# Five adapter tables free of the start-up staging, tile 0 conditioned ahead of tile 1, and a shared bank for the turned quantised tile

## Chip, cores and metric

The kernel runs on the eight cores of one Trainium2 chip. The batch of 128 samples is shared out, 16 to a core; every core holds all the weights and works alone, so the time of a run is the device time of its slowest core, in microseconds (us).

## What is computed

The reference, cut to what matters (shapes of one core: 16 samples of 32 tokens by 512 channels):

```python
# a: conditioning, per sample b, over its 32 channels
h = gelu(einsum('bct,bch->bht', x * cmask, W_sess[sid]) + b_sess[sid])
a = (einsum('bht,hs->bst', h, W2) + b2) * tmask
# attention of 32 heads of 16, with rotary positions, and a gated 10-row prefix
q, k, v = split(a @ w_attn.T)
y = softmax(rope(q) rope(k)^T / 4, causal) @ v + gate * softmax(rope(q) ak^T / sqrt(512)) @ av
x = x + y @ w_proj.T
# a per-sample 512x512 table, then a quantised layer
y2 = einsum('bsi,boi->bso', x, weight[adapter_ids])
q = round(y2 / input_scale)
x = x + round((q * input_scale @ (w_ffn * w_scale).T + bias) / output_scale)
```

## The kernel before

**Tiles.** Each core has 16 samples in four tiles of 128 rows (four samples of 32 tokens). Every tile goes through conditioning, the query/key product, the value product, the scores, the prefix, attention, projection, the product with its four samples' own tables ("adapt"), quantisation, the feed-forward product and the output. The order on each engine is written out by hand at the end of each engine's block, and semaphores join the engines. Each function names the step and takes the tile's number t.

**Products in three passes.** A weight is split into a rounded part `_hi` (ScalarE, a copy into float32r) and the rest `_lo` (VectorE or GpSimd, raw minus high); activations likewise (`ath`/`atl`, `yh`/`yl`, `qh`/`ql`). TensorE then runs hi*hi, lo*hi and hi*lo with one accumulator. In `product_in` (line 318) this makes 24 matmuls for queries and keys and 12 for values.

**Start.** SP queues the loads in one order: the session weights, x of tile 0, constants, the query/key weights of chunk 0 (`load_wq(0)`), x of tile 1, chunks 1 to 3, x of tiles 2 and 3, the value weights. After x of tile 3 has landed come `w_proj`, `w_ffn` and the scales. TensorE: `hidden(0)` and `hidden(1)` (L277, x times the session weights), `condition(0)` (L293), `turn_a(0)` (L308, four transposes), `queries_keys(0)`. Between them ScalarE does the gelu (L601) and `at_high` (L605), VectorE `a_out` (L772, which adds the bias column `b2col` and waits for its four small loads), `wq_low` and `at_low`. A tile's `hidden` waits for its x.

**Tables.** The 16 tables of 1 MB each are fetched by GpSimd with indirect DMAs (`fetch_lora`, L1001) into five slots, `n % 5`, but for the last four, which go to `late`, memory that the query/key weights `wqk` hold until the last query/key product. Before the tables come, the slots hold raw weights: 0 to 2 the attention weights `wq_raw`, 3 `wp_raw`, 4 `wf_raw`. So tables 0 to 2 are fetched when the attention weights have been split, table 3 when `w_proj` has been, and table 4 when `w_ffn` has been (`wf_low`, L801), in tile 1. Tables 4 to 8 are then issued together; `adapt(1)` needs 4 to 7, `adapt(2)` needs 8 to 11, `adapt(3)` 12 to 15. Each group also waits for `y2_done` (the slots are read) and `pat_done` of the current tile.

**A tile of the loop (t = 1 to 3)** on TensorE: `scores(t)`, `prefix_scores(t)`, `turn_x(t-1)`, `queries_keys(t+1)`, `values(t)`, `adapt(t-1)` (L481), `attend(t)` (L428), `turn_prefix_weights(t)` (L417), `turn_q(t-1)` (L494), `turn(t+1)` (L379), `turn_values(t)` (L438, L442), `feed_forward(t-1)` (L507), `project(t)` (L457). PSUM has eight banks. `turn_q(t-1)` writes bank B_MIX, where `turn_prefix_weights(t)` has just put its result, and so waits for `pat_kept`, ScalarE's copy out of it (`keep_prefix_weights`, L640). The value product has a bank of its own, B_V, emptied by ScalarE in `keep_v` (L612), four copies of 32 partitions into the block diagonal `vbd`; `attend` waits for the fourth.

## Time and profile before

| | |
|---|---|
| median of 3 runs | 145.96 us (143.43 to 149.35) |
| the profiled execution's own time | 143.49 us |
| its span on the slowest core (core 7) | 141.5 us |
| spans of the eight cores | 135.4 to 141.5 us |
| TensorE busy, core 7 | 123.9 us (88%) |
| VectorE / ScalarE / GpSimd busy | 84.3 / 56.2 / 46.8 us |
| DMA moved | 25.22 MB, mean 178 GB/s |

The span runs from the first to the last instruction of a core; the execution's time is 1.99 us longer, for what lies around it. The busy shares say that TensorE is the engine that matters. They are means over stages with different limits, so the gaps of TensorE, and what ended each, are what is to be read. The granted clock of a core is the mean of TensorE's two levels, 2.4 GHz (1.0) and 1.2 GHz (0.5).

### The profile page before, as it was taken

To read this page: it belongs to the slowest core of one execution; us is meant where nothing else is said; L and a number is where in the kernel's file an instruction comes from. 1 tells how busy PE (TensorE), PEld (TensorE's weight loads), DVE (VectorE), ACT (ScalarE), POOL (GpSimd) and SP (SyncE) were. 2 spreads that over 40 slices of the span, in tenths; PEclk is the share of its full clock that TensorE was granted. 3 is DMA by queue.
4 is the path that set the end of the run, shared out by engine and by line. 5 is a ranking of instruction groups with operands and counts; after the bars stand their busy time and mean duration, and the time that the engine had idled before them with its cause. 6 is when DMAs were issued, how large, how long until landed. Compare 5 with 4: busy or idle time off the path is not lost.

```text
span 141.5 us, 2924 instructions; the slowest of 8 cores (135.4 to 141.5 us)
## 1 busy us (share of the span) xinstructions
PE 123.9 (88%) x1219; PEld 87.2 (62%) x1219; DVE 84.3 (60%) x161; ACT 56.2 (40%) x91; POOL 46.8 (33%) x44
## 2 busy tenths in 40 slices
PE   6948699998999769999979999968999949799980
PEld 2711577354886657886468688724987715686470
DVE  3651870978957571869985378815414963434373
ACT  0361740669813966321556042061721380403110
POOL 7493000076698710013208800281853010012000
PEclk9996558999999999999999999999999999999999
DMA  1879999850099662000001999947999997000102
GB/s 33 235 201 254 319 269 295 276 160 0 5 239 398 257 218 83 5 0 0 0 0 35 364 294 252 415 206 232 324 317 327 283 364 310 7 0 16 60 5 74
DMA packets 8093, 25.22 MB, mean 178 GB/s; under 512 B 2440, under 2 KB 2832, under 8 KB 6032
## 3 DMA queue, kind: packets, MB, share of 16 engines
q0 software_dynamic: 2304, 16.78, 35.3%
q1 hardware_dynamic: 4736, 8.19, 18.8%
q10 hardware_dynamic: 1040, 0.06, 0.5%
q8 instruction: 10, 0.16, 0.5%
q14 instruction: 3, 0.02, 0.1%
...
## 4 chain that ended last, share of the span: by engine, by line
PE 48%; DMA 26%; DVE 8%; ACT 7%; issue 4%; POOL 3%; SPq 2%; POOLq 0%; ACTq 0%
DMA s_lora<-in_w_lora,s_lora_rows 20%; PE ps L318 16%; PE ps L481 10%; DMA s_x<-in_x 5%; PE ps L457 4%; POOL s_lora L1001 3%; PE ps L507 3%; PE ps L428 2%; PE ps L293 2%; PE ps L277 2%; ACT s_vbd L612 1%; PE ps L438 1%; PE ps L352 1%; PE ps L417 1%; DVE s_kbd L817 1%
## 5 line engine op out<-in xcount | busy, mean ns | idle before, releaser
L1001 POOL DMA_INDIRECT s_lora<-in_w_lora,s_lora_rows x12 | 11.8, 983 | 13.5 <-DVE s_wf_lo L801 6.1
L318 PE MATMUL ps<-s_wqk_hi,s_ath 128*128 128x512 f32 x32 | 14.2, 443 | 1.1 <-ACT s_ath L605 0.7
L481 PE MATMUL ps<-s_lora,s_work 128*32 128x512 f32 x96 | 10.9, 595 | 3.3 <-DMA s_lora<-in_w_lora,s_lora_rows 3.3
L612 ACT ACTIVATE s_vbd<-ps 32x512 f32<-32x512 f32 x16 | 9.7, 606 | 9.8 <-PE ps L318 9.6
L318 PE MATMUL ps<-s_wqk_lo,s_ath 128*128 128x512 f32 x32 | 13.5, 422 | 0.0
L318 PE MATMUL ps<-s_wqk_hi,s_atl 128*128 128x512 f32 x32 | 13.5, 422 | 0.0
L985 POOL TENSOR_TENSOR s_pa<-s_pa,s_sma 128x320 f32<-128x320 f32 x4 | 2.9, 737 | 28.3 <-DVE s_sma L856 28.3
L993 POOL TENSOR_TENSOR s_wv_lo<-s_lora,s_wv_hi 128x512 fp32r<-128x512 f32 x4 | 5.0, 1278 | 18.6 <-DVE s_kbd L823 16.9
L817 DVE TENSOR_TENSOR s_kbd<-ps,s_cst 128x512 f32<-128x512 f32 x8 | 5.2, 686 | 7.1 <-PE ps L318 7.1
L481 PEld LDWEIGHTS ps<-s_lora,s_work 128*32 128x32 f32 x96 | 3.2, 109 | 9.5 <-issue 9.5
L318 PEld LDWEIGHTS ps<-s_wqk_hi,s_ath 128*128 128x128 f32 x32 | 6.7, 209 | 3.6 <-issue 1.2
L318 PEld LDWEIGHTS ps<-s_wqk_hi,s_atl 128*128 128x128 f32 x32 | 6.6, 206 | 1.8 <-DVE s_atl L777 0.2
L318 PEld LDWEIGHTS ps<-s_wqk_lo,s_ath 128*128 128x128 f32 x32 | 6.7, 210 | 1.4
L981 POOL TENSOR_TENSOR s_kbd<-s_kbd 128x512 f32<-128x512 f32 x3 | 5.3, 1781 | 4.9 <-DVE s_kbd L819 4.9
L885 DVE TENSOR_TENSOR s_x<-s_x,ps 128x512 f32<-128x512 f32 (+1 forms) x5 | 2.9, 581 | 6.6 <-PE ps L457 6.6
L277 PE MATMUL ps<-s_x,s_wbd 64*128 64x512 f32 x16 | 4.5, 641 | 2.3 <-DMA s_x<-in_x 2.3
L640 ACT ACTIVATE s_paT<-ps 80x512 f32<-80x512 f32 x4 | 2.4, 592 | 10.5 <-PE ps L417 10.5
L318 PE MATMUL ps<-s_wv_hi,s_ath 128*128 128x512 f32 x16 | 6.5, 405 | 0.0
L862 DVE STREAM_TRANSPOSE s_pT<-s_pr 128x512 f32<-128x512 f32 x8 | 5.5, 701 | 1.3 <-ACT s_pr L631 1.3
L318 PE MATMUL ps<-s_wv_hi,s_atl 128*128 128x512 f32 x16 | 6.3, 393 | 0.0
L318 PE MATMUL ps<-s_wv_lo,s_ath 128*128 128x512 f32 x16 | 6.2, 389 | 0.0
L892 DVE TENSOR_SCALAR s_o_odd<-ps,s_sc 128x256 f32<-128x256 f32 (+1 forms) x3 | 1.7, 573 | 7.5 <-PE ps L481 7.5
...
## 6 DMA issues: line engine op xcount, KB each, us to landing
...
s_lora<-in_w_qkv SPq DMA_DIRECT2D x1, 1024.0 KB, 14.0
...
```

The costliest lines, as they stand in the source:

```text
L277: m = pe.matmul(ps[:, B_H[t][j], :], wbd[r, t, :, :].rearrange("p a h -> p (a h)"), x1[r, t, :], start=True, stop=True)
L318: m = pe.matmul(ps[:, third, :], (ath, atl)[a][:, t, c, :], w, start=(c == 0 and n == 0), stop=(c == KC - 1 and n == 2))
L457: m = pe.matmul(ps[:, PROJ[k], columns(t, k)], (yh, yl)[a][:, c, :], wp[b][:, c, columns(t, k)], start=(n == 0 and c == 0), stop=(n == 2 a ...
L481: m = pe.matmul(ps[rows_of(b), Y2[k], to], work[:, c * P + TOK * b:c * P + TOK * (b + 1)], table(BPT * t + b)[:, c * CH + to.start:c * CH ...
L507: m = pe.matmul(ps[:, Z[k], to], (qh, ql)[a][:, c, :], wf[b][:, c, to], start=(n == 0 and c == 0), stop=(n == 2 and c == KC - 1), skip_gro ...
L612: m = act.activation(vbd[r, :, b, 0:HD], ps[r, B_V, :].rearrange("p (h d) -> p h d", d=HD), ACT.Copy)
L817: dve.tensor_tensor(heads(rot)[:, :, :, lo:lo + half], heads(ps[:, B_Q:B_K + 1, :])[:, :, :, hi:hi + half], table("sin")[:, :, :, lo:lo + ...
L862: dve.transpose(pT[:, k, :, :].rearrange("p h q -> p (h q)"), pr[:, k, :, :].rearrange("p h q -> p (h q)")).then_inc(S["tr_done"], 1)
L885: dve.tensor_tensor(x1[:, t, columns(t, k)], x1[:, t, columns(t, k)], ps[:, PROJ[k], columns(t, k)], ALU.add).then_inc(S["x1_done"], 1)
L981: pool.tensor_tensor(qk[:, 0, :], qk[:, 0, :], rot[:, 0, :], ALU.add).then_inc(S["rope_q"], 1)
L993: pool.tensor_tensor(wv[1][:, c, :], wq_raw[:, c, 2 * CH:], wv[0][:, c, :].bitcast(F32), ALU.subtract).then_inc(S["v_low"], 1)
L1001: pool.indirect_dma_start(table(n), None, lora_src, bass.IndirectOffsetOnAxis(ap=lora_rows[:, n:n + 1].bitcast(U32), axis=0)).then_inc(arr ...
```

## The change

Seven edits, which go together:

1. `wp_raw` and `wf_raw` get memory of their own, under the low parts: the names are opened and closed before `wp_lo` and `wf_lo` are laid out, so that `wp_low` and `wf_low` write each chunk over the raw chunk that they read. Slots 3 and 4 are free from the start.
2. GpSimd fetches tables 3 and 4 once the value weights have landed (`wv_in`), before `wv_low`; tables 0 to 2 as before. Tile 1 then issues four tables (5 to 8) and waits no more for `wf_low`.
3. In tile 2, tables 12 and 13 are issued as soon as the last query/key product is done, ahead of `normalise_prefix(2)` and `rope(3)` (before: behind them).
4. SP's order: query/key chunk 1 goes ahead of x of tile 1, the value weights ahead of x of tile 3.
5. TensorE: `condition(0)` and `turn_a(0)` ahead of `hidden(1)`; `condition(1)` inside `queries_keys(0)`, ahead of its last chunk; `turn_a(1)` right behind it. `condition(0)` now waits for the whole of `wbd` (`w_placed` 3). ScalarE and VectorE follow: `at_high(0)` ahead of `wq_high(1)`, `activate(1)` ahead of `wq_high(3)`, `at_high(1)` right behind; `a_out(1)` ahead of `rope(0)`, `at_low(1)` right behind it.
6. `keep_v(0)` is shared: two copies on ScalarE, two on VectorE, and on ScalarE ahead of `prefix_weights(0)`. The copies of tiles 1 to 3 stay.
7. For tiles 0 to 2 `turn_q` writes the values' bank B_V. It waits no more for `pat_kept`, and stands behind `turn(t+1)`. `values(t)`, from t = 2, waits for `q_low(t-2)` in place of its wait for `v_kept`.

```diff
-        wp = [sb("wp_hi", [P, KC, CH], F32R), sb("wp_lo", [P, KC, CH], F32R)]
-        wf = [sb("wf_hi", [P, KC, CH], F32R), sb("wf_lo", [P, KC, CH], F32R)]
+        wp_high, wf_high = sb("wp_hi", [P, KC, CH], F32R), sb("wf_hi", [P, KC, CH], F32R)
+        with ExitStack() as early:
+            se = lambda name, shape, dt=F32: early.enter_context(nc.sbuf_tensor("s_" + name, shape, dt))
+            wp_raw, wf_raw = se("wp_raw", [P, KC * CH]), se("wf_raw", [P, KC * CH], I32)
+        wp, wf = [wp_high, sb("wp_lo", [P, KC, CH], F32R)], [wf_high, sb("wf_lo", [P, KC, CH], F32R)]
...
-        PROJ, XT, Y2, QT, Z = (B_MIX, B_Q), (B_Z, B_K), (B_Z, B_V), (B_MIX, B_S), (B_Z, B_S + 1)
+        PROJ, XT, Y2, Z = (B_MIX, B_Q), (B_Z, B_K), (B_Z, B_V), (B_Z, B_S + 1)
+        QT = lambda t: (B_MIX, B_S) if t == TILES - 1 else (B_V,)
...
             load_wq(0)
+            load_wq(1)
             load_x(1)
-            for c in range(1, KC):
-                load_wq(c)
+            load_wq(2)
+            load_wq(3)
             load_x(2)
+            sp.dma_start(wq_raw[:, :, 2 * CH:], wq_src[:, :, 2 * CH:]).then_inc(wv_in, 16)
             load_x(3)
-            sp.dma_start(wq_raw[:, :, 2 * CH:], wq_src[:, :, 2 * CH:]).then_inc(wv_in, 16)
...
                     pe.wait_ge(S["zeroed"], 1)
+                    pe.wait_ge(S["w_placed"], 3)
...
                         pe.wait_ge(S["hi_w"], c + 1)
+                        if c == KC - 1:
+                            condition(1)
...
             def values(t):
-                last(pe, "v_kept", t)
                 if t == 0:
                     done(pe, "a_out", 2)
+                if t >= 2:
+                    done(pe, "q_low", t - 2)
...
             def attend(t):
-                done(pe, "v_kept", t)
+                pe.wait_ge(S["v_kept"], t + 2)
...
             def turn_q(t):
-                if t + 1 < TILES:
-                    done(pe, "pat_kept", t + 1)
-                else:
+                if t == TILES - 1:
                     whole(pe, "x1_done", t)
...
             hidden(0)
-            hidden(1)
             condition(0)
             turn_a(0)
+            hidden(1)
             queries_keys(0)
+            turn_a(1)
             hidden(2)
-            condition(1)
             for c in range(KC):
                 prefix(c)
             turn(0)
-            turn_a(1)
...
                 turn_prefix_weights(t)
-                turn_q(t - 1)
                 if more:
                     turn(t + 1)
+                turn_q(t - 1)
...
-                for b in range(BPT):
+                for b in range(BPT // 2 if t == 0 else BPT):
...
+            keep_v(0)
             prefix_weights(0)
-            keep_v(0)
...
+            def keep_v():
+                done(dve, "v_done", 0)
+                for b in range(BPT // 2, BPT):
+                    r = rows_of(b)
+                    m = dve.tensor_copy(vbd[r, :, b, 0:HD], ps[r, B_V, :].rearrange("p (h d) -> p h d", d=HD))
+                m.then_inc(S["v_kept"], 1)
...
             shift_prefix(0)
+            keep_v()
+            prefix_sums(0)
             a_out(3)
-            prefix_sums(0)
...
+            pool.wait_ge(S["rows_ready"], 1)
+            pool.wait_ge(wv_in, 16)
+            for n in range(3, SLOTS):
+                fetch_lora(n)
             done(pool, "rope_k", 0)
...
             normalise_prefix(0)
-            done(pool, "att_done", 0, GROUPS)
-            pool.wait_ge(S["wp_low"], KC)
-            fetch_lora(3)
             for t in range(1, TILES):
                 more = t + 1 < TILES
+                if t + 2 == TILES:
+                    done(pool, "qk_done", TILES - 1)
+                    for n in range(BATCH - LATE, BATCH - LATE // 2):
+                        fetch_lora(n)
                 normalise_prefix(t)
                 if more:
                     rope(t + 1)
-                if t + 2 == TILES:
-                    for n in range(BATCH - LATE, BATCH - LATE // 2):
-                        fetch_lora(n)
                 if more:
                     done(pool, "y2_done", t - 1)
                     done(pool, "pat_done", t)
-                    if t == 1:
-                        pool.wait_ge(S["wf_low"], KC)
-                        fetch_lora(4)
```

The lines of the kernel after stand 4 to 14 further down than those of the kernel before (L277 is L281, L293 is L298, L318 is L323, L481 is L489, L1001 is L1015).

TensorE at the start, before: `hidden(0)` and `hidden(1)` in one row (L277), then `condition(0)` (L293), `turn_a(0)` (L308) and the first of the 24 query/key matmuls.

```order
L520 MATMUL ps<-s_wsess,s_kT 128x64 x4
L277 MATMUL ps<-s_x,s_wbd 128x512 x4
L293 MATMUL ps<-s_g_even,s_w2bd 64x512 x2
L308 MATMUL ps<-s_cst,s_am_even 128x128 x4
L318 MATMUL ps<-s_wqk_hi,s_ath 128x512
```

The same place after.

```order
L526 MATMUL ps<-s_wsess,s_kT 128x64 x4
L281 MATMUL ps<-s_x,s_wbd 128x512 x2
L298 MATMUL ps<-s_g_even,s_w2bd 64x512 x2
L313 MATMUL ps<-s_cst,s_am_even 128x128 x4
L281 MATMUL ps<-s_x,s_wbd 128x512 x2
L323 MATMUL ps<-s_wqk_hi,s_ath 128x512
```

Two of the four `hidden` matmuls, those of tile 1, moved behind the conditioning and the transposes of tile 0.

TensorE in tile 1 from `adapt(0)` (L481) to the first pass of `feed_forward(0)` (L507), before: `turn_q(0)` (L494, reads `s_o_even`) stands ahead of `turn(2)` (L379, reads `s_kbd`).

```order
L481 MATMUL ps<-s_lora,s_work 32x512 x16
L428 MATMUL ps<-s_vbd,s_pT 32x68 x32
L417 MATMUL ps<-s_cst,s_pa 80x128 x4
L494 MATMUL ps<-s_cst,s_o_even 128x128 x4
L379 MATMUL ps<-s_cst,s_kbd 128x128 x8
L438 MATMUL ps<-s_paT,s_avbd 128x128 x4
L442 MATMUL ps<-s_cst,s_work 128x4x32 x4
L507 MATMUL ps<-s_wf_hi,s_qh 128x512 x4
```

And after.

```order
L489 MATMUL ps<-s_lora,s_work 32x512 x16
L436 MATMUL ps<-s_vbd,s_pT 32x68 x32
L425 MATMUL ps<-s_cst,s_pa 80x128 x4
L387 MATMUL ps<-s_cst,s_kbd 128x128 x8
L500 MATMUL ps<-s_cst,s_o_even 128x128 x4
L446 MATMUL ps<-s_paT,s_avbd 128x128 x4
L450 MATMUL ps<-s_cst,s_work 128x4x32 x4
L513 MATMUL ps<-s_wf_hi,s_qh 128x512 x4
```

The eight transposes of `turn(2)` now stand between `turn_prefix_weights(1)` and `turn_q(0)`.

GpSimd from its last mask of the start to the tables of tile 1, before (L993 splits the value weights, L997 `w_proj`, L981 is `rope`, L985 `normalise_prefix`).

```order
L1010 TENSOR_SCALAR s_o_odd<-s_places,s_own_len 128x512
L993 TENSOR_TENSOR s_wv_lo<-s_lora,s_wv_hi 128x512 x4
L1001 DMA s_lora<-in_w_lora,s_lora_rows 128x2048 x3
L997 TENSOR_TENSOR s_wp_lo<-s_lora,s_wp_hi 128x512 x2
L981 TENSOR_TENSOR s_kbd<-s_kbd 128x512
L997 TENSOR_TENSOR s_wp_lo<-s_lora,s_wp_hi 128x512 x2
L985 TENSOR_TENSOR s_pa<-s_pa,s_sma 128x320
L1001 DMA s_lora<-in_w_lora,s_lora_rows 128x2048
L985 TENSOR_TENSOR s_pa<-s_pa,s_sma 128x320
L981 TENSOR_TENSOR s_kbd<-s_kbd 128x512
L1001 DMA s_lora<-in_w_lora,s_lora_rows 128x2048 x5
```

And after, up to tables 12 and 13 (`s_late`).

```order
L1024 TENSOR_SCALAR s_o_odd<-s_places,s_own_len 128x512
L1015 DMA s_lora<-in_w_lora,s_lora_rows 128x2048 x2
L1007 TENSOR_TENSOR s_wv_lo<-s_lora,s_wv_hi 128x512 x4
L1015 DMA s_lora<-in_w_lora,s_lora_rows 128x2048 x3
L1011 TENSOR_TENSOR s_wp_lo<-s_wp_raw,s_wp_hi 128x512 x2
L995 TENSOR_TENSOR s_kbd<-s_kbd 128x512
L1011 TENSOR_TENSOR s_wp_lo<-s_wp_raw,s_wp_hi 128x512 x2
L999 TENSOR_TENSOR s_pa<-s_pa,s_sma 128x320 x2
L995 TENSOR_TENSOR s_kbd<-s_kbd 128x512
L1015 DMA s_lora<-in_w_lora,s_lora_rows 128x2048 x4
L1003 TENSOR_TENSOR s_o_even<-s_o_even,s_bi 128x512
L1015 DMA s_late<-in_w_lora,s_lora_rows 128x2048 x2
```

Two fetches moved ahead of the split of the value weights; the group of tile 1 went from five to four, and the fetches of tables 12 and 13 stand right behind `add_bias(0)` (L1003).

## Rows read from the trace of the kernel before

**Rows 1.** Spans of the cores, with each core's mean granted clock.

```profile
core 0: 141.0 us, clock 0.974
...
core 4: 136.9 us, clock 0.988
...
core 6: 135.4 us, clock 1.000
core 7: 141.5 us, clock 0.964
```

**Rows 2.** Who waited for whom, TensorE, core 7: us in total, times, longest.

```profile
PE ps L481 <- DMA s_lora<-in_w_lora,s_lora_rows: 3.3, 2, 2.1
PE ps L277 <- DMA s_x<-in_x: 2.3, 1, 2.3
PE ps L494 <- ACT s_paT L640: 2.2, 3, 0.7
...
PE ps L428 <- ACT s_vbd L612: 1.0, 1, 1.0
```

**Rows 3.** Timeline of TensorE, core 7, 11 to 18 us: start, duration, what.

```profile
11.87 1.88 PE L293 MATMUL ps<-s_g_even,s_w2bd 128*64 128x512 f32 x4
...
16.40 0.80 PE L318 MATMUL ps<-s_wqk_hi,s_ath 128*128 128x512 f32 x1 [0.69 <-ACT s_ath L605]
16.99 0.63 PE L318 MATMUL ps<-s_wqk_lo,s_ath 128*128 128x512 f32 x1
17.42 0.63 PE L318 MATMUL ps<-s_wqk_hi,s_atl 128*128 128x512 f32 x1
```

**Rows 4.** Timeline of TensorE, core 6, 11 to 16 us.

```profile
11.38 1.08 PE L293 MATMUL ps<-s_g_even,s_w2bd 128*64 128x512 f32 x4
...
15.72 0.39 PE L318 MATMUL ps<-s_wqk_hi,s_ath 128*128 128x512 f32 x1
15.95 0.39 PE L318 MATMUL ps<-s_wqk_lo,s_ath 128*128 128x512 f32 x1
```

**Rows 5.** Timeline of ScalarE, core 7, 8 to 15 us.

```profile
8.55 1.26 ACT L601 ACTIVATE s_g_even<-ps,s_hbias 128x512 f32<-128x512 f32 x2 [1.24 <-PE ps L277]
...
13.66 1.06 ACT L589 ACTIVATE s_wqk_hi<-s_lora 128x1024 fp32r<-128x1024 f32 x1 [2.89 <-DMA s_lora<-in_w_qkv]
```

**Rows 6.** The four `b2col` loads, core 7: issues (first and last start), and issue to landing.

```profile
L584 ACTq DMA_DIRECT2D s_b2col<-in_b x4: 437/486/583, 3.1 to 4.7; - x4
...
DMA to landing us min/median/max: 6.5/7.5/8.7
```

**Rows 7.** Timeline of VectorE, core 4, 8 to 13 us: `a_out(0)`.

```profile
12.72 0.75 DVE L772 SCALAR_TENSOR_TENSOR s_am_even<-ps,s_b2col,s_work 128x512 f32<-128x512 f32 x1 [3.75 <-PE ps L293]
```

**Rows 8.** Timelines of ScalarE, GpSimd and TensorE, core 7, 45 to 49 us.

```profile
45.01 2.45 ACT L612 ACTIVATE s_vbd<-ps 32x512 f32<-32x512 f32 x4
...
47.18 0.74 POOL L985 TENSOR_TENSOR s_pa<-s_pa,s_sma 128x320 f32<-128x320 f32 x1
...
48.59 0.63 PE L417 MATMUL ps<-s_cst,s_pa 128*80 128x128 f32 x4
```

**Rows 9.** The chain that ended last, core 7, at tables 4 to 7: start, us.

```profile
78.05 14.95 DMA s_lora<-in_w_lora,s_lora_rows
```

**Rows 10.** Timelines of TensorE, GpSimd and ScalarE, core 7, 97 to 116 us.

```profile
97.77 0.63 PE L417 MATMUL ps<-s_cst,s_pa 128*80 128x128 f32 x4
...
99.17 0.94 POOL L1001 DMA_INDIRECT s_lora<-in_w_lora,s_lora_rows  x1 [3.24 <-PE ps L417]
100.38 0.93 POOL L1001 DMA_INDIRECT s_lora<-in_w_lora,s_lora_rows  x1 [0.27 <-issue]
...
114.53 2.46 ACT L612 ACTIVATE s_vbd<-ps 32x512 f32<-32x512 f32 x4
...
115.38 3.64 PE L481 MATMUL ps<-s_lora,s_work 128*32 128x512 f32 x32 [2.12 <-DMA s_lora<-in_w_lora,s_lora_rows]
```

**Rows 11.** Line 1001 between 36 and 50 us (tables 0 to 3), core 7: issue to landing.

```profile
DMA to landing us min/median/max: 6.8/8.0/9.8
```

More of the change, by code:

```diff
@@ L247, in _ @@
             load_wq(0)
+            load_wq(1)
             load_x(1)
[L249 to L250 removed]
+            load_wq(2)
+            load_wq(3)
             load_x(2)
+            sp.dma_start(wq_raw[:, :, 2 * CH:], wq_src[:, :, 2 * CH:]).then_inc(wv_in, 16)
             load_x(3)
[L253 removed]
             sp.dma_start(gate[:, :], gating.rearrange("(a b) -> a b", a=1).to_broadcast([P, 1])).then_inc(gate_in, 16)
             sp.wait_ge(x_in[TILES - 1], 16)
[L256 to L257 removed]
+            sp.dma_start(wp_raw[:, :].rearrange("p (c o) -> p c o", c=KC), w_proj.rearrange("(c p) o -> p c o", p=P)).then_inc(wp_in, 16)
+            sp.dma_start(wf_raw[:, :].rearrange("p (c o) -> p c o", c=KC), w_ffn.rearrange("(c p) o -> p c o", p=P)).then_inc(wf_in, 16)
             for dst, src in ((sc[:, 0:1], in_scale), (sc[:, 1:2], out_scale), (ws[:, :], w_scale), (bi[:, :].bitcast(I32), bias)):
@@ L493, in turn_q @@
                     for c in chunks(t, k):
-                        m = pe.transpose(ps[:, QT[k], chunk(c)], o[t % 2][:, chunk(c)], ident)
+                        m = pe.transpose(ps[:, QT(t)[k], chunk(c)], o[t % 2][:, chunk(c)], ident)
                     m.then_inc(S["q_turned"], 1)
@@ L655, in q_high @@
                     so_far(act, "q_turned", t, k)
-                    act.activation(flat_c(qh[:, :, :])[:, columns(t, k)], ps[:, QT[k], columns(t, k)], ACT.Copy, bias=-MAGIC).then_inc(S["q_high"], 1)
+                    act.activation(flat_c(qh[:, :, :])[:, columns(t, k)], ps[:, QT(t)[k], columns(t, k)], ACT.Copy, bias=-MAGIC).then_inc(S["q_high"], 1)
             def round_z(t):
@@ L665, in _ @@
             wq_high(0)
+            at_high(0)
             wq_high(1)
-            at_high(0)
             wq_high(2)
+            activate(1)
             wq_high(3)
-            activate(1)
+            at_high(1)
             activate(2)
@@ L675, in _ @@
             spread_keys(0)
-            at_high(1)
             wv_high(2)
@@ L897, in q_low @@
                     so_far(dve, "q_high", t, k)
-                    dve.scalar_tensor_tensor(flat_c(ql[:, :, :])[:, columns(t, k)], ps[:, QT[k], columns(t, k)], -MAGIC,
+                    dve.scalar_tensor_tensor(flat_c(ql[:, :, :])[:, columns(t, k)], ps[:, QT(t)[k], columns(t, k)], -MAGIC,
                                              flat_c(qh[:, :, :])[:, columns(t, k)].bitcast(F32), ALU.add, ALU.subtract).then_inc(S["q_low"], 1)
@@ L927, in _ @@
             wq_low(3)
+            a_out(1)
             rope(0)
-            a_out(1)
+            at_low(1)
             keep_prefix_keys()
             spread_keys(0)
-            at_low(1)
             prefix()
```

9 lines of the change are left out of this document (2 added, 7 removed).

## Prediction

> **What bounds the kernel now.** I read the spans of the cores first [rows 1]. Twice the missing share of the clock, times the span, is a core's time at the lower level of 1.2 GHz: 2 x 0.036 x 141.5 = 10.2 us on core 7, 7.3 on core 0, 3.3 on core 4, none on core 6. The slowest core is the one that ran longest at the lower level, and the fastest (135.4 us) never did. Second I read whom TensorE waits for [rows 2], as it is busy 88% of the span. Four waits are touched by the change: 3.3 us for tables (two times: 1.2 ahead of `adapt(1)`, 2.1 ahead of `adapt(2)`), 2.3 for x of tile 1, 2.2 for `pat_kept` (three times 0.7), 1.0 for `keep_v(0)`. They sum to 8.8 us. Third come the timelines around each wait, for what is late next.
>
> **Start (edits 4 and 5).** Before, condition(0) stood behind the wait for x of tile 1. It ran from 11.87 to 13.75 on core 7 [rows 3], and 2.65 us later, at 16.40, the first query/key matmul started. Now condition(0) needs only the gelu, done at 8.55 + 1.26 = 9.81 [rows 5], and takes 1.08 at the full clock [rows 4]: done at 10.9. But then `a_out(0)` needs the four `b2col` loads. These landed between 4.7 + 6.5 = 11.2 and 3.1 + 8.7 = 11.8 on core 7 [rows 6]; on core 4 `a_out(0)` started only at 12.72 [rows 7]. I take 12.2, between these. Adding the same 2.65 gives 14.85. Now hidden(1) stands in that stretch. It is a pair like condition(0), 1.08 at the full clock [rows 4] and 1.88 at the lower [rows 3], and covers the 0.69 for which TensorE waited for `at_high` [rows 3]: 0.4 to 1.2 more. So queries_keys(0) starts between 15.25 and 16.05, middle 15.6: 0.8 earlier. x of tile 1 now comes behind chunk 1 and should land when chunk 1 did, by 13.66 [rows 5]; TensorE comes to it at about 14.0, so I cost this edit at nothing. If that cover is gone, each us of lateness costs one us, since all of TensorE's queue stands behind hidden(1).
>
> Clock: matmuls of 512 columns start 0.43 apart at the lower level [rows 3] and 0.23 at the upper [rows 4]. Core 7's 10.2 us at the lower level began near 12, so they cover some 13 of the 24 query/key matmuls: 13 x 0.20 = 2.6 us. In the change TensorE is emptier up to 13 us (condition(0) alone between 9.9 and 12.9), but from turn_a(0) on it has no gap. I take a low stretch as on core 4 (3.3 us, 8 matmuls at the spacing of rows 3, 1.6 us): 1.0 gained. Bounds from the rows: no low matmul, 2.6 gained; all 24 low, 4.8, that is 2.2 lost. With the start's own bounds (0.3 to 1.2) this term is 1.8 gained, between 1.9 lost and 3.8 gained.
>
> On the row, how long the clock stays low differs between cores of one program by 10 us [rows 1]. The Trainium skill (TensorE: Matmul & The Clock Gate, Part 1) says that the gate follows how busy the array has been recently, and that its timing runs free of the kernel's start. The trace agrees with the second half: eight cores with the same instructions fell at different moments or not at all. The first half speaks against this change, which empties TensorE ahead of 13 us; that case is the rival on the clock below.
>
> condition(1) and turn_a(1) only move within TensorE's own row, and `at_high(1)` leaves ScalarE's chain to activate(3) while condition(1) leaves the stretch beside it. Cost nothing; cover is the 24 matmuls under which gelu and splits run. If it fails, queries_keys(1) waits as now, 0.4 us.
>
> **keep_v(0) (edit 6).** ScalarE's four copies ran from 45.01 for 2.45 us [rows 8]. attend(0) was ready 1.0 before its start [rows 2]. Two copies take 1.2, so even from 45.01 they end at 46.2; VectorE's two have no row, the nearest is `a_out` on a whole bank at 0.75 [rows 7], 1.5 for both, ending near 46. So the 1.0 goes. Late next is GpSimd: normalise_prefix(0) ends at 47.18 + 0.74 = 47.92 [rows 8], behind the split of w_proj, and L417 can't start ahead of it: 47.95 in place of 48.59. I take 0.7 (bounds 0 and 1.0). Behind the two copies on VectorE wait `prefix_sums(0)` and `a_out(3)`; GpSimd is busy until 47.18 anyway.
>
> **turn_q (edit 7).** In tiles 1 and 2 the wait of 0.7 for ScalarE's copy is now covered by the eight transposes of turn(t+1), which stood behind it anyway: 2 x 0.7. In tile 3 there is no turn. turn_q(2) runs at once, but turn_values(3) then waits for the same copy; gained is turn_q's own time, about 0.5. Together 1.9. `q_high` finds its input at the old time, and between turn_q and feed_forward stand the eight matmuls of turn_values. Bounds: 0.5 (only the last) and 2.2.
>
> **Tables (edits 1 to 3).** adapt(1) waited for table 7, issued at 78.05 and landed at 93.0 [rows 9], in a group of five of which four were needed. Now three are needed, and the group no longer waits for `wf_low`. The yardstick is tables 0 to 2: the longest landing is 9.8 after issue [rows 11]. A first issue comes 0.77 behind pat_done (98.40 to 99.17), the next 1.2 later each [rows 10], so three tables are there 0.8 + 2.4 + 9.8 = 13.0 us behind pat_done. adapt(1) comes nearly 20 behind it. The 1.2 goes whole.
>
> adapt(2): the same count before gives 115.38 - 98.40, 17 us [rows 10]; the 4 us over 13.0 are the queue of tables 12 and 13, issued only 5 us ahead of this group. They now go at qk_done(3), some 4 us earlier, behind a group that has one table less, so this backlog should be gone. TensorE comes to adapt(2) at 115.38 - 2.12 = 113.26, 14.9 behind pat_done, 14.1 with turn_q's wait gone. 13.0 fits. Late next is keep_v(3) on ScalarE, done at 114.53 + 2.46 = 116.99 [rows 10], while adapt(2) would be done at 113.26 + 3.5: 0.25 of the 2.1 is lost. Gained: 1.2 + 1.85 = 3.05 (bounds 0.5 and 3.3). GpSimd holds normalise_prefix(2) and rope(3) behind two issues of 1.2, all within the 8 us until L417 of tile 2. The early tables 3 and 4 share the DMA engines with w_proj and w_ffn, which ScalarE takes up only at 37 and 53 us: nothing.
>
> **Sum.** 1.8 + 0.7 + 1.9 + 3.05 = 7.45 us; 141.5 - 7.45 = 134.05, and with the 1.99 around the span 136.0 for an execution like the profiled one (143.49). The median before is 145.96, 2.47 above that. Half of this I add, since waits for tables, now gone, are what would stretch in the slower runs: 137.2.
>
> **Rivals.**
> - *The clock stays low through queries_keys(0).* TensorE holds 1.1 us of work between 9 and 13. Against it: no gap from turn_a(0) on. Price: the term goes from 1.8 gained to 1.9 lost: 137.2 + 3.7 = 140.9.
> - *The tables still end the wait.* If the eight cores' transfers bound each other, adapt(2) waits as before and adapt(1) by half: 2.7 lost, 139.9. For: mean traffic around 300 GB/s there. Against: rows 11.
> - *The start gives nothing.* b2col lands at 12.7 or later, and the clock is as before; the new order then doesn't do what it says: 137.2 + 1.8 = 139.0.
> - *Slower than before: x of tile 1 holds TensorE's queue.* It now shares the engines with chunks 1 to 3; if they all end together instead of in order, it lands late and hidden(1) blocks queries_keys(0). From 13.7 + 8.8 = 22.5 us on, the change is slower than before; with the clock low as well, from about 19. At a landing of 22 with the low clock: 137.2 + 3.7 + 8.0 = 148.9. Against: chunk 1 landed by 13.66 with x of tile 1 ahead of it.
>
> **Chances.** Forecast 0.62, clock 0.14, tables 0.12, start 0.10, x holds the queue 0.02. The range is 133.5 (clock never low: 2.0 less, and the profiled execution's own level) to 142.0 (clock rival and a bit of the tables one). A measurement of this kernel tells about 2% from no change, 2.9 us. Faster 0.93 (all but some of the clock and tables cases together), same 0.05, slower 0.02.
>
> **What would show it.** Right: the waits of L481 for DMA gone in the list of waits, or under 0.5; L494's for s_paT only once, 0.3; L428's gone at tile 0; the first query/key matmul near 15.6; condition(0) near 10. Wrong: a wait of hidden(1) for s_x above 0.5, cores with clocks under 0.96, a wait of adapt(2) over 1 us, or a new wait of L428 for keep_v in tile 3 over 0.5.

## The result, and the profile after

The kernel after took 141.78 us (median of 4 runs, 140.66 to 142.92), the kernel before 144.82 us (4 runs, 143.43 to 149.35): ratio 0.988, 95% interval [0.983, 0.992]. Here and below a ratio compares only executions in which both halves of the chip ran alike; where a kernel had fewer than two of these, no interval is given, and its median proves no difference. The medians differ by 3.0 us, where the forecast was 8.8; the ratio is 1.8 us of some 144. The interval lies clear of 1, but within the 2% that the prediction took as its yardstick, so by that yardstick the result is "same" (chance given: 0.05) and not "faster" (0.93). The profiled execution took 141.86 us, 1.6 less than that of before. Spans of the cores after, as [rows 1]:

```profile
core 0: 138.8 us, clock 0.963
...
core 4: 137.9 us, clock 0.996
core 5: 130.8 us, clock 0.997
core 6: 130.5 us, clock 1.000
core 7: 137.8 us, clock 0.994
```

The mean of the eight is 134.35, against 138.85 in the profiled execution of before: the mean core gained 4.5 us and the slowest 2.7, because three cores (0, 4, 7) stand some 4 us or more behind the others (130.5 to 133.9). Why these three is the question.

A second loss stands in no span. The profiled execution's time is 3.06 us longer than its slowest span, where 1.99 was forecast. In ten executions of the change this part is 2.06 to 3.51, mean 2.8; in 45 of the kernel before it is 1.93 to 2.20, mean 2.05. So some 0.8 us of what the cores gained is not in the time. No run shows what it is.

Whom TensorE waits for on core 0, the slowest, as [rows 2] (us, times, longest):

```profile
PE ps L489 <- DMA s_lora<-in_w_lora,s_lora_rows: 2.7, 1, 2.7
PE ps L313 <- DVE s_am_even L777: 2.0, 1, 2.0
PE ps L298 <- ACT s_g_even L606: 1.5, 1, 1.5
...
PE ps L446 <- ACT s_paT L645: 0.7, 2, 0.4
...
PE ps L425 <- POOL s_pa L999: 0.3, 1, 0.3
```

The waits of `hidden` for x of tile 1, of `attend(0)` for `keep_v(0)` and of `turn_q` for `pat_kept` (2.2 in all) are gone; what replaced the last is 0.7 at `turn_values` (L446) and 0.3 at L425. The wait for tables happens once where it happened twice, but that one is 2.7 us. New are 1.5 ahead of `condition(0)` (L298, for the gelu) and 2.0 ahead of `turn_a(0)` (L313, for `a_out(0)`), where core 7 of before had waited 0.85. In all, TensorE waited 3.4 us in this stretch of core 0, and 3.8 in that of core 7 of before (2.3 + 0.85 + 0.69): the wait has mostly moved.

The start on core 0, TensorE, 7 to 20 us, as [rows 3]:

```profile
7.56 1.13 PE L281 MATMUL ps<-s_x,s_wbd 64*128 64x512 f32 x4
10.15 1.08 PE L298 MATMUL ps<-s_g_even,s_w2bd 128*64 128x512 f32 x4 [1.46 <-ACT s_g_even L606]
13.19 1.11 PE L313 MATMUL ps<-s_cst,s_am_even 128*128 128x128 f32 x4 [1.96 <-DVE s_am_even L777]
14.23 2.08 PE L281 MATMUL ps<-s_x,s_wbd 64*128 64x512 f32 x4
16.24 0.79 PE L323 MATMUL ps<-s_wqk_hi,s_ath 128*128 128x512 f32 x1
```

`condition(0)` is where it was forecast (10.15), at full clock. Then TensorE stood for 1.96 us, and the four transposes and `hidden(1)` behind it ran at the lower level: 2.08 us against 1.13 for the same operation at 7.56. The first query/key matmul is at 16.24, forecast 15.6, before 16.40. The granted clock of this core reads 0.57 from 12 to 20 us.

The start on core 4, TensorE, 3 to 20 us:

```profile
5.00 1.81 PE L526 MATMUL ps<-s_wsess,s_qT 128*128 128x64 f32 x8
...
9.17 2.08 PE L281 MATMUL ps<-s_x,s_wbd 64*128 64x512 f32 x4
12.71 1.97 PE L298 MATMUL ps<-s_g_even,s_w2bd 128*64 128x512 f32 x4 [1.46 <-ACT s_g_even L606]
15.53 1.11 PE L313 MATMUL ps<-s_cst,s_am_even 128*128 128x128 f32 x4 [0.84 <-DVE s_am_even L777]
16.57 2.08 PE L281 MATMUL ps<-s_x,s_wbd 64*128 64x512 f32 x4
18.58 0.79 PE L323 MATMUL ps<-s_wqk_hi,s_ath 128*128 128x512 f32 x1
19.17 0.63 PE L323 MATMUL ps<-s_wqk_lo,s_ath 128*128 128x512 f32 x1
19.60 0.63 PE L323 MATMUL ps<-s_wqk_hi,s_atl 128*128 128x512 f32 x1
```

Here everything ran at 1.2 GHz from the first product (L526) on: `hidden(0)` takes 2.08, `condition(0)` 1.97, and the first query/key matmul is at 18.58. Core 7 is alike (19.29). I call a core cold if, as here, it is at the lower level from that first product through `hidden(0)`.

The chain that ended last, core 0, in tile 2 (start, us, what), as [rows 9, 10]:

```profile
94.25 0.58 PE ps L425 x4
...
95.59 0.98 POOL s_lora L1015
...
98.12 13.07 DMA s_lora<-in_w_lora,s_lora_rows
111.19 0.25 issue
111.43 5.29 PE ps L489 x32
```

`pat_done(2)` is at 94.83 and the third table lands at 111.19, 16.4 us behind it: the yardstick of the forecast said 13.0 [rows 11]. TensorE waited 2.71, and `adapt(2)` behind the wait took 5.29 us instead of 3.64 [rows 10], as the clock fell in it (granted clock 0.72 from 111 to 117 us): 4.4 us lost at this one place. On cores 3, 4 and 7 the wait was 1.25, 1.70 and 1.29, on core 2 0.20; on 1, 5 and 6 there was none. What each core moved from 98 to 104 us (last column GB/s):

```profile
core 0: us, PE busy (x) PEld busy (x) DVE busy (x) ACT busy (x) POOL busy (x), PEclk, DMA share, GB/s
98.00:104.00 6.00, 6.00 (x74) 4.54 (x76) 2.91 (x6) 2.28 (x4) 4.19 (x4) 1.00 0.90 243
...
core 6: us, PE busy (x) PEld busy (x) DVE busy (x) ACT busy (x) POOL busy (x), PEclk, DMA share, GB/s
98.00:104.00 6.00, 6.00 (x93) 4.71 (x92) 4.60 (x8) 1.75 (x3) 1.00 (x1) 1.00 1.00 410
...
core 7: us, PE busy (x) PEld busy (x) DVE busy (x) ACT busy (x) POOL busy (x), PEclk, DMA share, GB/s
98.00:104.00 6.00, 6.00 (x34) 5.12 (x33) 2.87 (x5) 3.39 (x6) 4.91 (x6) 1.00 0.59 187
```

The neighbours 6 and 7 move 597 together, 0 and 1 243 + 348 = 591 (4 and 5: 199 + 392 = 591; 2 and 3: 315 + 332 = 647). In three of the four pairs the core whose group was issued first has the larger share: core 6 issued at 91.66, core 7 at 97.66. The exception is core 2, issued at 92.46 and ahead of core 3 (93.8). The Trainium skill (DMA: Bandwidth & Descriptors, Bandwidth, Measured) says that the two cores of an HBM pair get about half of its bandwidth each, near 358 GB/s, when both stream. The trace fits sharing (three sums within 6 of each other), but differs on the halves, 187 to 410, over these 6 us, and on the sum, 591 to 647.

The landing of the third table says the same. In the eight profiled kernels with the tables' edits in which these groups of three wait for `pat_done` (after, e2, e4, e5, e6, e8, e9 and e11), I compared the two cores of the pairs 4/5 and 6/7. On the core whose group was issued first, the longest landing was 9.2 to 10.7 us after its issue; on its neighbour, issued 0.4 to 6.0 us later, 11.7 to 13.6, in all 16 pairs without an overlap. The first core waited at most 0.24 us ahead of `adapt(2)`, the second 1.1 to 3.2. (On cores 0 to 3 many landings are missing from the records.) Where tables 12 and 13 are issued only some 4 us ahead of the group, as in the kernel before, the first core is no better off: its longest landing was 12.2 on cores 4 and 6 of before, against 12.1 and 13.6 on 5 and 7. So issuing these two sooner helped the first core of a pair by 2 us or so, and its neighbour hardly. A core that is late from its start thus finds its tables later still.

### The profile page after: what moved, and what is told of

It reads as the page before. It is cut to its first block, busy times and chain, and to the rows that moved or that the text cites. A ratio compares the mean times of both kernels' runs of the same rounds, so it can differ in the third digit from the quotient of the medians.

```text
span 138.8 us, 2921 instructions; the slowest of 8 cores (130.5 to 138.8 us)
## 1 busy us (share of the span) xinstructions
PE 124.4 (90%) x1219; PEld 86.5 (62%) x1219; DVE 85.9 (62%) x163; ACT 54.9 (40%) x89; POOL 47.2 (34%) x44
## 4 chain that ended last, share of the span: by engine, by line
PE 71%; DMA 9%; DVE 6%; POOL 5%; issue 4%; ACT 3%; DVEq 0%; ACTq 0%; POOLq 0%
PE ps L323 21%; PE ps L489 12%; DMA s_lora<-in_w_lora,s_lora_rows 9%; PE ps L465 6%; PE ps L513 5%; PE ps L281 3%; PE ps L520 3%; PE ps L406 2%; PE ps L446 2%; PE ps L298 2%; PE ps L436 2%; POOL s_wp_lo L1011 2%; PE ps L425 2%; PE ps L526 2%; PE ps L415 2%
## 5 line engine op out<-in xcount | busy, mean ns | idle before, releaser
L1015 POOL DMA_INDIRECT s_lora<-in_w_lora,s_lora_rows x12 | 12.1, 1010 | 20.4 <-DMA s_lora<-in_w_qkv 9.3
L489 PE MATMUL ps<-s_lora,s_work 128*32 128x512 f32 x96 | 12.6, 669 | 2.7 <-DMA s_lora<-in_w_lora,s_lora_rows 2.7
L617 ACT ACTIVATE s_vbd<-ps 32x512 f32<-32x512 f32 x14 | 8.5, 607 | 15.5 <-PE ps L323 15.4
L323 PE MATMUL ps<-s_wqk_hi,s_ath 128*128 128x512 f32 x32 | 13.7, 429 | 0.0
L323 PE MATMUL ps<-s_wqk_hi,s_atl 128*128 128x512 f32 x32 | 13.1, 409 | 0.0
L323 PE MATMUL ps<-s_wqk_lo,s_ath 128*128 128x512 f32 x32 | 13.0, 407 | 0.0
L999 POOL TENSOR_TENSOR s_pa<-s_pa,s_sma 128x320 f32<-128x320 f32 x4 | 3.5, 874 | 22.4 <-DVE s_sma L869 22.4
L489 PEld LDWEIGHTS ps<-s_lora,s_work 128*32 128x32 f32 x96 | 3.2, 120 | 10.5 <-issue 10.5
L323 PEld LDWEIGHTS ps<-s_wqk_hi,s_ath 128*128 128x128 f32 x32 | 6.4, 200 | 4.4 <-issue 3.1
L1015 POOL DMA_INDIRECT s_late<-in_w_lora,s_lora_rows x4 | 3.8, 945 | 10.2 <-PE ps L323 9.3
L323 PEld LDWEIGHTS ps<-s_wqk_lo,s_ath 128*128 128x128 f32 x32 | 6.4, 201 | 1.3
L323 PEld LDWEIGHTS ps<-s_wqk_hi,s_atl 128*128 128x128 f32 x32 | 6.3, 197 | 1.5
L1003 POOL TENSOR_TENSOR s_o_even<-s_o_even,s_bi 128x512 f32<-128x512 f32 x2 | 2.6, 1292 | 13.1 <-DVE s_o_even L916 13.1
L323 PE MATMUL ps<-s_wv_hi,s_ath 128*128 128x512 f32 x16 | 6.5, 405 | 0.0
L323 PE MATMUL ps<-s_wv_hi,s_atl 128*128 128x512 f32 x16 | 6.3, 395 | 0.0
L323 PE MATMUL ps<-s_wv_lo,s_ath 128*128 128x512 f32 x16 | 6.3, 392 | 0.0
L610 ACT ACTIVATE s_ath<-ps 128x512 fp32r<-128x512 f32 x4 | 2.4, 594 | 9.6 <-PE ps L313 9.6
```

Of the source, the lines that this page charges most:

```text
L323: m = pe.matmul(ps[:, third, :], (ath, atl)[a][:, t, c, :], w, start=(c == 0 and n == 0), stop=(c == KC - 1 and n == 2))
L489: m = pe.matmul(ps[rows_of(b), Y2[k], to], work[:, c * P + TOK * b:c * P + TOK * (b + 1)], table(BPT * t + b)[:, c * CH + to.start:c * CH ...
L617: m = act.activation(vbd[r, :, b, 0:HD], ps[r, B_V, :].rearrange("p (h d) -> p h d", d=HD), ACT.Copy)
L999: pool.tensor_tensor(pa[:, :, :], pa[:, :, :], sma[:, :].unsqueeze(2).broadcast_to([P, HEADS, AD]), ALU.mult).then_inc(S["norma_done"], 1)
L1015: pool.indirect_dma_start(table(n), None, lora_src, bass.IndirectOffsetOnAxis(ap=lora_rows[:, n:n + 1].bitcast(U32), axis=0)).then_inc(arr ...
```

## The experiments

All changes of code below are against the kernel named. "Prefix" is the start of the first `prefix` matmul, the end of the start-up.

**Which part gives what.** e1 is the kernel before with edits 4 and 5; e2 with edits 1 to 3; e3 with edits 6 and 7; e4 is the kernel after without edits 4 and 5 (e2 and e3 together). The diffs are the parts of the one above.

e1: 

> The kernel before with edits 4 and 5 alone (order of SP's loads; tile 0 conditioned ahead of tile 1). Theory A (the start gives the slowest core nothing, because TensorE is emptier ahead of 13 us and the clock stays low for longer): ratio 0.99 to 1.01, the first query/key matmul 0.5 to 1 us earlier on cores whose warm-up matmuls brought the clock up, most cores with mean clock under 0.98. Rival B (the start is worth its forecast term of 1.8 us, and the loss lies elsewhere): ratio 0.985 to 0.99.

e2: 

> The kernel before with edits 1 to 3 alone (raw weights of their own, tables 3 and 4 early, tables 12 and 13 ahead of normalise_prefix). Theory A (tables 9 to 11 land as late as before, since the two cores of a pair slow each other's transfers): only the 1.2 us ahead of adapt(1) goes, the wait ahead of adapt(2) stays at 1.5 to 3 us on the slower cores, ratio 0.985 to 0.995. Rival B (the backlog was the cause and is gone): both waits gone, ratio near 0.975.

e3: 

> The kernel before with edits 6 and 7 alone (keep_v(0) shared, turn_q in the values' bank). Worked out: 0.7 + 1.9 us of TensorE waits go, ratio 0.98, if nothing takes their place. Theory A (what TensorE saves ahead of the tables is given back as a longer wait for tables, since these are issued behind pat_done and take a fixed time): turn_q's 0.7 of tiles 1 and 2 come back in the waits of adapt(1) and adapt(2), which grow by 0.7 each, ratio 0.988 to 0.995.

e4: 

> The changed kernel with edits 4 and 5 undone. Theory A (the start gives the slowest core nothing): ratio to the kernel before as that of the change, 0.98 to 0.99. Rival B (the start is worth 1.8 us in it): 0.995 to 1.0.

Against 144.48 us of before on that chip: e1 146.28 (no interval for it; 144.01 to 147.86), e2 141.38, ratio 0.969 [0.962, 0.977]; e3 144.26, 1.000 [0.995, 1.004]; e4 140.33, 0.973 [0.968, 0.977].

- The start's edits do not gain: without them the change stands at 0.973, where with them it stood at 0.988 (0.978 when repeated, below). Both theories of e4 (0.98 to 0.99, and 0.995 to 1.0) missed. That the edits lose is clear against the first of these numbers, and not against the second, whose interval overlaps e4's. e1's median shows no loss.
- The tables' edits by themselves gain more than the whole change does. The medians differ by 3.1 us, the ratio is 4.4 (interval 3.4 to 5.5), where 3.05 was forecast. The wait ahead of `adapt(1)` is gone on all cores; that ahead of `adapt(2)` is still up to 1.8, on four cores. So the ratio is rival B's, but the second wait is not gone, as B had it; why the gain exceeds the two waits is open.
- The banks' edits gain nothing alone (theory A had 0.988 to 0.995). Their waits are gone, and the time comes back where the next one is: TensorE reaches the tables sooner, and waits 1.3 to 3.9 us ahead of `adapt(2)`, most on the cores that were earliest. Behind such a wait the clock fell on several cores, as here in e3, core 2, where `adapt(2)` took 6.54 us in place of 3.64:

```profile
110.12 6.54 PE L484 MATMUL ps<-s_lora,s_work 128*32 128x512 f32 x32 [3.34 <-DMA s_lora<-in_w_lora,s_lora_rows]
```

**The change again, and with the clock held up.** e5 is the change. e6 adds dummy matmuls into an unused bank in the two gaps of the start:

```diff
+            def keep_busy(n):
+                pe.wait_ge(S["w_placed"], 3)
+                for _ in range(n):
+                    pe.matmul(ps[:, B_Y, :], warm[:, 0:P], warm[:, :], start=True, stop=True)
             hidden(0)
+            keep_busy(5)
             condition(0)
+            keep_busy(4)
             turn_a(0)
```

e5: 

> The changed kernel itself, beside the next three on one chip. Ratio to the kernel before 0.985 to 0.99 as measured. Theory A' (the start costs because the clock, where the nine warm-up matmuls did not bring it up, now comes back only at 20 us): every core whose hidden(0) takes 2.1 us starts queries_keys(0) near 18.6 and is among the slowest.

e6: 

> The changed kernel with dummy matmuls (128x512 bf16, into bank B_Y, which nothing reads then) where TensorE waits at the start: five behind hidden(0), four behind condition(0). Theory A' (the empty TensorE keeps the clock low): on cores with a slow hidden(0) the clock comes back before queries_keys(0), its first matmul at 16 to 17 and the product with the prefix near 24.5 in place of 28, on the others no low stretch in queries_keys(0); ratio 0.965 to 0.975. Rival B (the order of the loads or the wait for b2col is what costs): nothing moves by more than 0.5 us, ratio 0.985 to 0.99.

Against 145.49: e5 142.88, 0.978 [0.966, 0.990]; e6 140.01, 0.957 [0.951, 0.964], both lower than expected, and their intervals just apart (one of e6's six executions took 151.43). In e5 core 1 was cold (prefix at 27.89) and the slowest. In e6, core 0:

```profile
9.15 1.25 PE L330 MATMUL ps<-s_warm 128*128 128x512 bf16 x5
10.68 1.08 PE L298 MATMUL ps<-s_g_even,s_w2bd 128*64 128x512 f32 x4 [0.27 <-ACT s_g_even L613]
11.69 1.04 PE L330 MATMUL ps<-s_warm 128*128 128x512 bf16 x4
12.60 0.66 PE L313 MATMUL ps<-s_cst,s_am_even 128*128 128x128 f32 x4
...
14.24 0.50 PE L323 MATMUL ps<-s_wqk_hi,s_ath 128*128 128x512 f32 x1
```

The gaps are full, the transposes take 0.66 instead of 1.11, and the first query/key matmul is at 14.24 in place of 16.24. Core 3 of e6 was cold:

```profile
9.17 2.08 PE L281 MATMUL ps<-s_x,s_wbd 64*128 64x512 f32 x4
...
16.05 1.13 PE L281 MATMUL ps<-s_x,s_wbd 64*128 64x512 f32 x4
17.11 0.50 PE L323 MATMUL ps<-s_wqk_hi,s_ath 128*128 128x512 f32 x1
```

It was back at the full clock at `hidden(1)`, started the query/key product at 17.11 in place of 18.58, and the prefix at 25.85 in place of 27.9. Nothing but TensorE's idle time was changed, so the clock in the start is shown as a cause of the late prefix. The dummies did less than expected on single cores (core 1's `hidden(1)` still took 2.08, core 3 was expected near 24.5), and of the 2.9 us between the medians of e5 and e6 some 0.7 lie outside the spans (2.9 there, 2.1 here). Over all profiles:

| start order | profiles | cold cores | prefix, mean of cores | prefix, latest core, mean |
|---|---|---|---|---|
| old | 8 | 8 of 64 | 24.96 | 26.74 |
| new (e1, e5, e11, after) | 4 | 6 of 32 | 25.50 | 27.98 |
| new, with dummies (e6, e13) | 2 | 2 of 16 | 24.36 | 26.12 |
| old, with dummies (e9) | 1 | 1 of 8 | 23.58 | 26.19 |

A cold core occurs in either order (17 of 120 cores; three more fell just ahead of `hidden(0)` or in it and are not counted). In the old order `hidden(0)` and `hidden(1)` are one row of 3.8 to 4.0 us, behind which the clock rose: seven of eight such cores had their prefix at 24.7 to 25.0, like any other, and the eighth at 26.25. In the new order all six had it at 27.9 to 28.1, and in each of the four profiles the slowest or second slowest core was one of them. The Trainium skill (TensorE: Matmul & The Clock Gate, Part 1) ties the gate to recent activity of the array; the trace agrees. On all other cores the orders are even: the mean prefix is 24.96 in the old order (56 cores) and 24.93 in the new (26). The best cores, which never fell, agree: 22.27 (after, core 6) and 22.28 (e12, core 0). So the new order gains nothing on a core that is not cold, and loses 3.0 on one that is.

**What the table wait is worth.** e7 is e4 without tables 9 to 11: neither fetched nor waited for, so that `adapt(2)` multiplies three samples by other tables. e8 is e4 with tables 12 and 13 issued behind 9 to 11 (edit 3 undone further).

```diff
-                    pe.wait_ge(*arrival(BPT * t + b))
+                    if not 9 <= BPT * t + b < 12:
+                        pe.wait_ge(*arrival(BPT * t + b))
...
-                    for n in range(SLOTS + BPT * (t - 1), min(SLOTS + BPT * t, BATCH - LATE)):
+                    for n in range(SLOTS + BPT * (t - 1), min(SLOTS + BPT * t, 9)):
```

e7: 

> The changed kernel with edits 4 and 5 undone, in which tables 9 to 11 are neither fetched nor waited for (adapt(2) computes with what lies in the slots): this prices the wait ahead of adapt(2), its own time and what it does to the clock. Theory: the wait of 1.5 to 2.7 us goes on all cores, and no adapt takes over 3.7 us; the slowest core gains 2 to 3 us against the same kernel with the tables (140.33 us), that is 137.5 to 138.5, ratio 0.95 to 0.96. Rival (the slowest core is set by the start): 139.5 or more.

e8: 

> The changed kernel with edits 4 and 5 undone, in which tables 12 and 13 are issued behind 9 to 11 in place of ahead of normalise_prefix(2). If the queue of tables 12 and 13 still delays 9 to 11, these land 1 to 3 us earlier and the wait ahead of adapt(2) falls from 1.5 to 2.7 us to under 1: 139 us, ratio 0.96. If the rate of the transfers alone sets the landing, with nothing queued ahead of them, the wait stays at 1.5 us or more and the ratio within 0.5% of 0.9725.

Against 145.49: e7 137.89, 0.950 [0.943, 0.957], with no wait on any core. By the medians the wait is worth 2.4 us of e4's 140.33, by the ratios 3.2 (different chips; e7 also moves three tables less). e8's median is 142.41 (no interval for it; 139.49 to 143.85), so its time settles nothing. Its trace says more. With no table queued ahead of the three, their longest landing was still 9.3 us after the issue on core 4, 9.6 on core 7, 11.7 on core 5 and 13.6 on core 6, and cores 5 and 6 waited 1.28 and 3.17: in the change the queue of tables 12 and 13 no longer is what holds them back. It also shows something that neither theory names: on core 1, TensorE in `scores(3)`, with seven tables under way:

```profile
103.47 0.67 PE L402 MATMUL ps<-s_kbd,s_qT 64*32 64x128 f32 x32
105.28 0.42 PE L402 MATMUL ps<-s_kbd,s_qT 64*32 64x128 f32 x4 [1.15 <-issue]
106.02 0.71 PE L402 MATMUL ps<-s_kbd,s_qT 64*32 64x128 f32 x28 [0.32 <-issue]
```

"issue" is time in which TensorE waited for nothing that the profile shows. It stood 0.8 to 1.5 us on cores 0 to 3, and the value product behind it ran partly at the lower level.

**Sooner, and split.** e9 is e4 with the dummies of e6 (behind `hidden(0)` and `condition(0)` of the old order), e10 is e4 with `if t == 1:` ahead of `done(pool, "pat_done", t)`, e11 is the change with edit 4 undone.

e9: 

> The change with the old start order (kernel of e4, 140.33 us) and the dummy matmuls of e6: five behind hidden(0), four behind condition(0). It completes a square: old order without and with them (e4 140.33, this), new order without and with them (e5 142.88, e6 140.01). Theory A (what the new order loses is TensorE's work ahead of 16 us, and with that filled the order itself is worth its 0.5 to 1 us again): the dummies help the old order less, as hidden(1) already stands close ahead of condition(0) there; this run 139.5 to 141.0, prefix no earlier than on e6's cores (22.8 to 25.9). Rival B (the dummies help any order by the same amount, and the new order is a loss of 2 us whatever the clock): this run 137 to 138.3.

e10: 

> Kernel of e4 (140.33 us), where tables 9 to 11 no longer wait for pat_done(2) but only for y2_done(1), some 1.5 us sooner; they still stand behind rope(3). Theory A (the landing is set by the issue plus the transfer time at the rate that the core's pair gets): landing 1.2 to 1.5 us sooner, adapt(2)'s waits 0.2 to 1.3 in place of 1.5 to 2.7, time 138.8 to 139.8. Rival B (the rate is set by what other cores move at that moment, and a sooner issue is paid back by a longer transfer): waits as on e4, time 140 to 141.

e11: 

> The change with edit 4 undone: SP's load order as before (x of tile 1 ahead of query/key chunk 1, x of tile 3 ahead of the value weights), all else as in the change (142.88 us when repeated). Theory A (what the start loses is TensorE's order: condition(0) alone ahead of 13 us and the clock low in the 24 query/key matmuls): 142.3 to 143.8, first query/key matmul and prefix as in the change (18.6 and 27.9 on a core whose warm-up brought nothing). Rival B (the loss is in the loads, chunks or value weights coming at another time): near e4, 140.0 to 141.2.

Against 144.10: e9 140.89, 0.975 [0.965, 0.985]; e10 144.76 and e11 142.31 (no interval for these two).

e11's median lies where theory A had it, but its executions (140.56 to 143.22) reach into rival B's range. The trace decides for A: its two cold cores start at 18.58 and have their prefix at 27.86 and 27.91, as in the change. So the order on TensorE costs, not the loads. e9's number is theory A's, but its trace doesn't allow the reading. Its two slowest cores (139.1, 139.4) are cores 0 and 5, with a stall in `queries_keys(1)` of 3.48 and 4.30; core 5:

```profile
30.76 0.47 PE L321 MATMUL ps<-s_wqk_hi,s_ath 128*128 128x512 f32 x1 [0.39 <-ACT s_g_odd L610]
35.52 0.79 PE L321 MATMUL ps<-s_wqk_lo,s_ath 128*128 128x512 f32 x1 [4.30 <-issue]
```

Without it the slowest would have been core 7 at 136.3. So e9 is inconclusive on what dummies give in the old order; its prefix (table above) says as much as in the new.

e10 missed both theories. Tables 9 to 11 were issued some 2 us sooner and nobody waited for them on cores 0 to 3, but these cores ended 7 us behind the others:

```profile
die 0 (median of its cores): 141.2 us, clock 0.957
die 1 (median of its cores): 133.8 us, clock 0.983
```

In all its six executions (144.14 to 161.08) cores 0 to 3 took longer than cores 4 to 7, by 6 us or more in the medians. On core 2 TensorE, in the code behind `adapt(1)`:

```profile
91.69 1.40 PE L432 MATMUL ps<-s_vbd,s_pT 128*32 128x68 f32 x55
93.52 0.33 PE L432 MATMUL ps<-s_vbd,s_pT 128*32 128x68 f32 x5 [0.43 <-issue]
94.24 0.32 PE L432 MATMUL ps<-s_vbd,s_pT 128*32 128x68 f32 x4 [0.39 <-issue]
...
96.43 0.71 PE L383 MATMUL ps<-s_cst,s_kbd 128*128 128x128 f32 x5 [0.86 <-issue]
```

Again stalls of the kind "issue", right when five tables are issued (92.2 to 98.1 us), and then a low clock through `feed_forward`. It may be that the wait for `pat_done`, which looked idle, keeps the issues clear of that code. That isn't shown: in e6's execution of 151.43 us cores 0 to 3 took longer too (146.6 to 149.2, against 130.8 to 138.5), with the wait in place.

**Which table is third.** e12 is e4, where the two tables issued at the last query/key product are 9 and 10, not 12 and 13; 11, 12, 13 go where 9, 10, 11 went. Moments and number of issues stay. e13 is the same on e6.

```diff
+LATE_ONES = [9, 10, 14, 15]
...
-            if n >= BATCH - LATE:
-                return late[:, n - (BATCH - LATE), :]
+            if n in LATE_ONES:
+                return late[:, LATE_ONES.index(n), :]
+            n -= 2 * (n > 10)
             return lora[:, n % SLOTS, :]
...
-                    for n in range(BATCH - LATE, BATCH - LATE // 2):
+                    for n in (9, 10):
...
+                    for n in (range(5, 9) if t == 1 else range(11, 14)):
```

e12: 

> Kernel of e4 (140.33 us, ratio 0.9725), where the two tables that are issued at the last query/key product are 9 and 10 (needed by adapt(2)) instead of 12 and 13 (needed by adapt(3)); 11, 12 and 13 are issued where 9, 10 and 11 were. As many transfers, at the same moments. Theory A (the wait of adapt(2) is the third table of a group that starts only at pat_done(2); its place in the row decides): table 11 lands some 12 us behind its issue, adapt(2) has no DMA wait on any core, adapt(3) none either, and the time comes to that of e7, 137.6 to 138.8, ratio 0.95 to 0.96. Rival B (what counts is the rate while both cores of a pair load): waits of 1 us or more stay at adapt(2) or turn up at adapt(3), time 139.5 to 141. Rival C (issue stalls of TensorE as in e10 turn up in the new place): cores 0 to 3 longer than 4 to 7 by 3 us or more.

e13: 

> The change with the dummy matmuls of e6 (140.01 us, ratio 0.9574) and the order of tables of e12. If both gains add: e6's less some 2 us, 137 to 138.6, ratio 0.94 to 0.95, prefix between 22.8 and 26 on all cores and no DMA wait at adapt(2). If the gain of the dummies was that of its chip and hour: no better than e12, ratio within 0.5% of it.

Against 144.83: e12 138.38, 0.957 [0.951, 0.964]; e13 136.76, 0.944 [0.938, 0.951]. No core of either waits for a table, at `adapt(2)` or `adapt(3)`, and `adapt(2)` takes its 3.6 us on all (on e12's core 0 it runs from 105.06 to 108.7, in pieces, as it reads two memories). Theory A held in the waits and the time, B and C fell; the group with table 11 in it landed sooner than A's 12 us on most cores (core 0: 6.9, 8.1 and 9.4). Spans of e13:

```profile
core 0: 134.6 us, clock 0.996
...
core 4: 135.4 us, clock 0.982
core 5: 131.8 us, clock 1.000
```

Both gains add up (e12 and e13 stand on one chip, 1.6 us apart). e13 is 5.6% below the kernel before, and, by ratios measured apart, some 3.4 to 4.4% below the change. Its time is within 0.5 us of what was forecast for the change; that is chance, as it has other edits.

## Why the prediction was wrong

The change gained, and the time lies in the range (near its upper end), but the size was a third of the forecast by the medians and less by the ratio (1.8 us, where 7.5 were forecast for executions like the profiled one). Taken by its own steps:

- **Start, 1.8 gained: the step that failed first.** Some of its places held: `condition(0)` near 10, no wait of `hidden(1)` for x, `a_out(0)` near 12.2 (12.38 on core 0). The 0.8 us at the first query/key matmul did not come: on cores that were not cold it started at 15.7 in the mean of the old order and 15.8 in the new. "From turn_a(0) on it has no gap" is true, but on core 0 the clock had fallen by then, behind the wait of 1.96: `hidden(1)` took 2.08 in place of 1.13. And the bound of 1.9 lost assumed a core that was at the full clock in `hidden(0)`: a cold core does not occur in [rows 3 to 5], and the old order cured it, because `hidden(0)` and `hidden(1)` ran back to back. On such a core the change takes 3.0 us longer to the prefix (28.0 against 25.0 in the mean), and every profile of the new order without dummies has one. e4 (0.973) against the change (0.988, and 0.978 when repeated) puts the whole term at 0.5 to 1.5% lost, 0.8 to 2.2 us, where 1.8 gained was forecast; these ratios were measured apart, and the smaller loss is within the noise. Nearest to it is the rival on the clock, which I gave 0.14. But that rival put the low stretch in `queries_keys(0)`; in the profile cores 0, 4 and 7 had only some six, four and one of its 24 matmuls at the lower level, and the loss lay ahead of it. That the time came within 1 us of this rival's 140.9 is in part luck.
- **keep_v(0), 0.7: held in the trace** (the wait for `s_vbd` is gone, 0.3 for `s_pa` came in its place), and no new wait came in tile 3.
- **turn_q, 1.9: held in the trace,** 2.2 of waiting became 0.7 at `turn_values`. But e3 shows that these two terms could not be added to the end: by themselves 2.6 forecast, 0.2 measured in the medians and nothing in the ratio. In e3 what TensorE gained ahead of a wait for a transfer was waited there; my sum took the tables as landed.
- **Tables, adapt(1), 1.2: held.** No core waits.
- **Tables, adapt(2), 1.85: the second step that failed.** The yardstick of 9.8 from issue to landing was taken at 36 to 50 us. It held within 1 us on the core of a pair that issued first (9.2 to 10.7), and failed on its neighbour (11.7 to 13.6; 13.07 on core 0). The backlog of tables 12 and 13, which the step took as the cause of the late landing, was the cause on the first core of a pair alone (12.2 before). On the slowest core the third table still landed 16.4 us behind `pat_done`, where it had been 17; and in e8, with nothing queued ahead, the landings were no sooner. The rival "the tables still end the wait" named this, and priced it at the waits alone; the low clock in `adapt(2)` adds up to 1.65 to them. Against e4, e7 and e12 measure the place at 2.4 and 2.0 us by the medians, 3.2 and 2.2 by the ratios. What cures it, at this rate, is that only one table of this tile is left in the late group: with the same transfers, e12 has no wait.
- **Around the span, 1.99: mis-sized.** It measured 3.06 in the profiled execution and 2.8 in the mean of ten. The extra part is there in e3 and e4 (2.6 and 2.8), not in e1 and e2 (2.0 and 2.1), nor in e6, e9, e10 and e13 (2.1 each), and part of it in e7, e8 and e12 (2.4 to 2.5). Its cause is open.
- **The sum of the slowest core.** I took terms from the slowest core of one execution; each of the failures at the start and at the tables hits some cores, and makes a different one the slowest.

The low end of the range is also mis-added: 137.2 less 2.0 and less 1.2 is 134.0, not 133.5. Of the rivals, x of tile 1 did not hold the queue, and "the start gives nothing" (139.0) was too kind.

Open: what the stalls called "issue" are. They come with many tables under way (e8, e10) or in `queries_keys(1)` (up to 4.30 in e9, 0.4 to 1.7 in five other kernels), mostly in kernels with the old start order. Nor does a run single out the neighbour as what slows a core's tables: no kernel was run with one core of a pair idle, and that reading rests on the 16 pairs and the windows above.
